# First loads over two queues, first norm ahead of the small rows, seven PSUM banks in slot 0, last expert added by TensorE

## The edit

The first loads are reordered and shared between SyncE's and ScalarE's queues. VectorE norms the first x before it splits Wg, and TensorE turns x before the 46 small rows (biases and the like), which now go into another bank. An Exp on one column stands first on ScalarE. In slot 0 the four banks that the scan uses later (`dtu`, `drive`) join the three `work` banks. The norms of slots 1 to 4 stand at ticks 0, 5, 13 and 15 of slot 0 rather than all at tick 6, and the second spread of slot 0 is issued before the remaining loads. In the last slot the output of the last expert is added by TensorE as it turns the output. All placement tables get other numbers.

```diff
-FIRST_NORMS = 6
+FIRST_NORMS = {1: 0, 2: 5, 3: 13, 4: 15}
-SPREAD_AT = (2, 4, 10)
+SPREAD_AT = (4, 5, 10)
-PAIR_TICKS = {1: (10, 13, 14, 15),
-              2: (0, 2, 5, 5, 6, 6, 7, 8, 9, 11, 14, 14, 14),
+PAIR_TICKS = {1: (11, 13, 15, 15),
+              2: (1, 2, 5, 5, 5, 6, 7, 9, 10, 11, 13, 14, 14),
...
-SETUP_AT = 31
+SETUP_AT = 44
-OUT_AT = {0: (3, 4, 3, 12, 11),
+OUT_AT = {0: (2, 5, 0, 6, 6),
...
-FRONT_AT = {0: (1, (14, 22, 21, 23, 23, 17, 25, 23, 26, 24, 26, 24, 26, 26, 26, 27, 28, 27, 33, 32, 36, 39)),
+FRONT_AT = {0: (1, (14, 22, 22, 24, 23, 14, 25, 23, 26, 24, 27, 25, 27, 31, 31, 31, 33, 32, 38, 37, 41, 44)),
...
+    def ring(use):
+        return use % (WB + 2 * H) if use < USES else use % WB
+    def last_in_ring(use):
+        return max((i for i in range(max(0, use - WB - 2 * H), use) if ring(i) == ring(use)), default=None)
...
+        work += dtu + drive
...
+        def turned(k, j):
+            return (dtu + drive)[j][:, 0:D] if k == K - 1 else bank[:, j * D:(j + 1) * D]
...
             sp.dma_start(x_unit(0), unit_rows(hidden, 0)).then_inc(ld_x[0], 16)
-            (the small rows, bg, Wg; W1 0-3; W2 0-1; W1 4-7; W2 2-3)
+            load_w1(0)
+            sp.dma_start(wg_in, Wg).then_inc(ld_wg, 16)
+            sp.dma_start(bg_sb[:, :], ...).then_inc(ld_wg, 16)
+            (W1 1; W2 0, 1; W1 2, 3; W2 4, 5; after the first spreads: W2 6, 7, the mixer's weights, x of units 3 and 4)
...
                     if k == 0:
+                        spread(k, 1)
                         load_rest()
...
             def adds(k, step):
                 for e in gates_at(k, step):
-                    if e >= 1:
+                    if e >= 1 and (k, e) != (K - 1, E - 1):
                         add_expert(k, e)
...
-            dve.wait_ge(ld_vec, 16 * 7)
-            split(wg_hi[:, :], wg_lo[:, :], wg_in, 0)
             pre_norm(0)
-            dve.wait_ge(cols_turned, 1)
-            v.tensor_copy(cols[:, :], bank[:, 0:ROWS]).then_inc(cols_made, 1)
             for e in range(E):
                 if e == 1:
                     pre_split(0)
+                    dve.wait_ge(ld_wg, 16 * 2)
+                    split(wg_hi[:, :], wg_lo[:, :], wg_in, 1)
+                    dve.wait_ge(cols_turned, 1)
+                    v.tensor_copy(cols[:, :], drive[1][:, 0:ROWS]).then_inc(cols_made, 1)
+                if e == 2:
+                    route_top(0)
                 if e == 3:
-                    route_top(0)
-                if e == 4:
                     route_rest(0)
...
         def _(act):
-            (gamma, beta, a_log loaded here)
-            act.wait_ge(cols_made, 1)
+            (the small rows loaded here: b1, conv_b, dt_b, d_par, b2)
             act.wait_ge(pool_setup, 2)
+            s.activation(warm[:, :], sp_bias[:, 0:1], ACT.Exp)
...
             pre_apply(0)
             x_high(0)
+            (issues W2 2, 3; W1 4-7; x of units 1 and 2)
             softmax_exp(0)
+            act.wait_ge(cols_made, 1)
...
             def turn_out(k):
+                bank_use(applied_o, k + 1)
+                if k == K - 1:
+                    pe.wait_ge(acc_added, ADDS * k + ADDS - 1)
+                    for j in range(tiles(k)):
+                        t_.matmul(turned(k, j), acc[:, j * P:(j + 1) * P], ident[:, :], start=True, stop=False)
+                    pe.wait_ge(gate_done, E * k + E)
+                    for j in range(tiles(k)):
+                        last = t_.matmul(turned(k, j), gated[:, (E - 1) % 2, j * P:(j + 1) * P], ident[:, :],
+                                         start=False, stop=True)
+                    last.then_inc(out_turned, 1)
+                    return
                 pe.wait_ge(acc_added, ADDS * k + ADDS)
-                bank_use(applied_o, k + 1)
...
-            pe.wait_ge(ident_made, 1)
-            pe.wait_ge(ld_vec, 16 * 7)
-            t_.transpose(bank[:, 0:ROWS], rows, ident[0:ROWS, 0:ROWS]).then_inc(cols_turned, 1)
             turn_x(0)
+            pe.wait_ge(ld_vec, 16 * 5)
+            t_.transpose(drive[1][:, 0:ROWS], rows, ident[0:ROWS, 0:ROWS]).then_inc(cols_turned, 1)
+            pe.wait_ge(split_made, 4)
             logits(0)
```

More of the change, by code:

```diff
@@ L43 @@
 TICKS = 16
-PAIR_TICKS = {1: (10, 13, 14, 15),
[6 rows of a table removed]
+PAIR_TICKS = {1: (11, 13, 15, 15),
[6 rows of a table added]
 GAP = {0: 0, 7: 1, 8: 0}
 PRE = ("norm", "rstd", "apply", "turn", "x_hi", "split", "logits", "top", "exp", "rest", "turn_cw", "cw_copy", "spread")
-PRE_AT = {1: (0, (50, 49, 42, 44, 45, 50, 52, 57, 60, 60, 62, 64, 57)),
[5 rows of a table removed]
-SETUP_AT = 31
-OUT = ("turn_out", "norm", "rstd", "apply", "affine")
-OUT_AT = {0: (3, 4, 3, 12, 11),
[L68 to L75, removed]
+PRE_AT = {1: (0, (34, 43, 38, 40, 45, 49, 52, 58, 58, 60, 64, 64, 53)),
[5 rows of a table added]
+SETUP_AT = 44
+OUT = ("turn_out", "norm", "rstd", "apply", "affine")
+OUT_AT = {0: (2, 5, 0, 6, 6),
+          1: (3, 2, 3, 14, 14),
+          2: (3, 8, 12, 12, 13),
+          3: (7, 8, 8, 16, 19),
+          4: (2, 4, 0, 15, 21),
+          5: (9, 12, 5, 29, 35),
+          6: (3, 1, 9, 14, 15),
+          7: (4, 4, 2, 11, 33),
+          8: (17, 40, 25, 49, 50)}
 FRONT = ("stats", "rstd", "apply", "turn", "xm_hi", "xm_lo", "in0", "x0", "in1", "x1", "in2", "z0", "in3", "z1",
          "x_proj", "low", "dt0", "dtr0", "dt1", "dtr1", "sp", "mix")
-FRONT_AT = {0: (1, (14, 22, 21, 23, 23, 17, 25, 23, 26, 24, 26, 24, 26, 26, 26, 27, 28, 27, 33, 32, 36, 39)),
[4 rows of a table removed]
-AFTER = ("proj", "m_add")
[L86 to L99, removed]
+FRONT_AT = {0: (1, (14, 22, 22, 24, 23, 14, 25, 23, 26, 24, 27, 25, 27, 31, 31, 31, 33, 32, 38, 37, 41, 44)),
[4 rows of a table added]
+AFTER = ("proj", "m_add")
+AFTER_AT = {0: (3, (0, 0)),
+            1: (4, (1, 3)),
+            2: (5, (16, 16)),
+            3: (6, (41, 49))}
+GATE_AT = {0: (16, 16),
+           1: (10, 10),
+           2: (15, 16),
+           3: (13, 16),
+           4: (12, 13),
+           5: (12, 13),
+           6: (14, 20),
+           7: (14, 16),
+           8: (4, 5)}
 def wait(eng, sem, value):
@@ L210, in w2_use @@
         return USES * k + ROUND_USES * (e // RE) + RE * M + e % RE
+    def ring(use):
+        return use % (WB + 2 * H) if use < USES else use % WB
+    @lru_cache(None)
+    def last_in_ring(use):
+        return max((i for i in range(max(0, use - WB - 2 * H), use) if ring(i) == ring(use)), default=None)
     with ExitStack() as ctx:
@@ L283, in macaron @@
         sp_bias = sb("sp_bias", [P, 3])
+        warm = sb("warm", [P, 1])
         sp_r = sb("sp_r", [P, H, UT])
@@ L321, in macaron @@
         ld_vec = sem("ld_vec")
+        ld_wg = sem("ld_wg")
         ld_mamba = sem("ld_mamba")
@@ L405, in x_unit, with unit_rows @@
             return xs[:, UNIT_AT[u]:UNIT_AT[u] + UNIT_TILES[u], :]
+        def turned(k, j):
+            return (dtu + drive)[j][:, 0:D] if k == K - 1 else bank[:, j * D:(j + 1) * D]
         block = ctx.enter_context(nc.Block())
+        def unit_rows(t, u):
+            b, at, n = UNITS[u]
+            return t[b, P * at:P * at + P * n].rearrange("(r p) d -> p r d", p=P)
         @block.sync
         def _(sp):
-            def unit_rows(t, u):
-                b, at, n = UNITS[u]
-                return t[b, P * at:P * at + P * n].rearrange("(r p) d -> p r d", p=P)
@@ L415, in _ @@
             sp.dma_start(x_unit(0), unit_rows(hidden, 0)).then_inc(ld_x[0], 16)
[L416 to L434, removed]
@@ L435, in _, with load_w1, load_w2 @@
-            load_w2((0, 1))
-            load_w1((4, 5, 6, 7))
-            load_w2((2, 3))
+            def load_w1(e):
+                sp.dma_start(w1_in[e], W1[e]).then_inc(ld_w1[e], 16)
+            def load_w2(e):
+                sp.dma_start(w2[:, e], W2[e].rearrange("(m p) d -> p m d", p=P)).then_inc(ld_w2[e], 16)
+            load_w1(0)
+            sp.dma_start(wg_in, Wg).then_inc(ld_wg, 16)
+            sp.dma_start(bg_sb[:, :], bg.rearrange("(a e) -> a e", a=1).to_broadcast([P, E])).then_inc(ld_wg, 16)
@@ L439, in load_rest @@
+            load_w1(1)
+            load_w2(0)
+            load_w2(1)
+            load_w1(2)
+            load_w1(3)
+            load_w2(4)
+            load_w2(5)
             def load_rest():
-                load_w2((4, 5, 6, 7))
-                for u in range(1, NU):
-                    load_x(u)
+                load_w2(6)
+                load_w2(7)
                 sp.dma_start(win_in, in_w).then_inc(ld_mamba, 16)
@@ L447, in load_rest @@
                 sp.dma_start(wout_sb[:, :, :], out_w.rearrange("(h p) n -> p h n", p=P)).then_inc(ld_mamba, 16)
+                sp.dma_start(gamma_h[:, :], gamma.rearrange("(a e) -> a e", a=1).to_broadcast([P, D])).then_inc(ld_mamba, 16)
+                sp.dma_start(beta_h[:, :], beta.rearrange("(a e) -> a e", a=1).to_broadcast([P, D])).then_inc(ld_mamba, 16)
```

(56 more changed lines are left out.)

## The program it belongs to

```python
x = hidden                                       # (2, 1024, 128)
x = x + 0.5 * ffn(layernorm(x))
x = x + mamba(layernorm(x))                      # in_proj, conv of 4 taps, scan over 16 states, out_proj
x = x + 0.5 * ffn(layernorm(x))

def ffn(x):                                      # 8 experts, the best 2 of each token, DFF = 512
    w = softmax(x @ Wg + bg)
    top_w, top_idx = top_k(w, 2)                 # normed to sum 1, scattered into cw
    out = 0
    for e in range(8):
        out = out + cw[:, e:e+1] * (gelu(x @ W1[e] + b1[e]) @ W2[e] + b2[e])
    return layernorm(out) * gamma + beta
```

## Baseline

| | before |
|---|---|
| time, median of 3 runs | 645.14 us (640.37 to 645.53) |
| the profiled execution: its time / its span | 644.12 us / 642.3 us |
| PE busy | 527.1 us (82%) |
| DVE busy | 451.0 us (70%) |
| ACT busy | 460.8 us (72%) |
| POOL busy | 409.0 us (64%) |
| PE busy in 0 to 20 / 20 to 40 / 40 to 60 us | 6.79 / 14.27 / 20.00 us |
| DVE busy in 420 to 490 us | 66.79 us of 70 |
| chain that ended last, by engine | PE 30%, DVE 21%, POOL 18%, ACT 15%, issue 12% |

### Profiler output for the unedited kernel

One profiled execution on the slowest core, in us unless ns is written; L12 is line 12 of the kernel. 1 busy time (PEld: TensorE's weight loads), 2 busy tenths in 40 slices (PEclk: granted clock), 3 DMA queues, 4 the chain that ended last, 5 costly groups with the idle time before them and its releaser, 6 DMA issues.

```text
span 642.3 us, 7343 instructions
## 1 busy us (share of the span) xinstructions
PE 527.1 (82%) x1903; PEld 337.9 (53%) x1903; DVE 451.0 (70%) x927; ACT 460.8 (72%) x723; POOL 409.0 (64%) x488
## 2 busy tenths in 40 slices
PE   2879868998997888895987897868987799949992
PEld 2768557555654444554544554525544555546650
DVE  3563048496986849897698999999997698942003
ACT  1547598989995898696799799858784597525630
POOL 1074016685697826989774999696999379920234
PEclk9989878999997998896998998977999599979997
DMA  7531022533351332533422434253344075002010
GB/s 215 143 114 48 11 83 45 149 71 89 69 150 49 58 115 66 164 116 88 124 70 65 151 83 131 67 163 97 106 126 120 1 196 148 1 1 82 19 45 21
DMA packets 39878, 58.75 MB, mean 91 GB/s; under 512 B 3398, under 2 KB 22532, under 8 KB 39836
## 3 DMA queue, kind: packets, MB, share of 16 engines
q1 hardware_dynamic: 39276, 58.14, 32.5%
q10 hardware_dynamic: 560, 0.15, 0.1%
HBM read 56.84 MB, written 1.44 MB: 91 GB/s over the span
## 4 chain that ended last, share of the span: by engine, by line
PE 30%; DVE 21%; POOL 18%; ACT 15%; issue 12%; SPq 2%; DMA 1%; DVEq 0%; POOLq 0%; ACTq 0%
PE work L1177 13%; DVE state L812 4%; DVE drive L817 4%; POOL seen_p L559 4%; POOL y_acc L576 4%; PE work L1141 4%; PE work L1142 3%; PE work L1143 3%; ACT decay L1066 3%; POOL y_acc L572 3%; ACT hid L951 2%; POOL acc L603 1%; DVE dtu L787 1%; ACT L1066 1%; POOL on L613 1%
## 5 line engine op out<-in xcount | busy, mean ns | idle before, releaser
L1177 PE MATMUL work<-hid,w 128*128 128x512 f32 (+1 forms) x576 | 237.8, 560 | 6.7 <-ACT hid L951 6.7
L951 ACT ACTIVATE hid<-work,cols 128x512 f32<-128x512 f32 (+1 forms) x288 | 176.4, 641 | 59.5 <-PE work L1143 57.4
L1177 PEld LDWEIGHTS work<-hid,w 128*128 128x128 f32 x576 | 111.4, 198 | 101.5 <-issue 81.6
L1141 PE MATMUL work<-x_hi,w_hi 128*128 128x512 f32 (+1 forms) x288 | 131.2, 456 | 31.7 <-DVE gated L747 19.7
L603 POOL TENSOR_TENSOR acc<-acc,gated 128x512 f32<-128x512 f32 (+1 forms) x54 | 65.6, 1214 | 78.5 <-DVE gated L747 76.9
L1142 PE MATMUL work<-x_lo,w_hi 128*128 128x512 f32 (+1 forms) x288 | 113.7, 395 | 0.0
L1143 PE MATMUL work<-x_hi,w_lo 128*128 128x512 f32 (+1 forms) x288 | 113.5, 394 | 0.0
L747 DVE SCALAR_TENSOR_TENSOR gated<-work,cols,cwB 128x512 f32<-128x512 f32 (+1 forms) x72 | 48.7, 686 | 81.9 <-PE work L1177 63.0
L559 POOL TENSOR_TENSOR seen_p<-state,bc 128x512 f32<-128x512 f32 (+1 forms) x79 | 83.5, 1057 | 19.8 <-DVE state L812 17.8
L1141 PEld LDWEIGHTS work<-x_hi,w_hi 128*128 128x128 f32 x288 | 59.3, 206 | 61.9 <-DVE gated L747 24.4
L572 POOL TENSOR_TENSOR y_acc<-y_acc,seen 128x512 f32<-128x512 f32 (+1 forms) x75 | 80.9, 1078 | 12.0 <-DVE seen L822 11.2
(11 more groups left out here) (147 smaller groups left out, 668.8 us busy)
## 6 DMA issues: line engine op xcount, KB each, us to landing
bc<-bc_scratch SPq DMA_DIRECT2D x48, 512.0 KB, 4.9
cwB<-gate_scratch SPq DMA_DIRECT2D x28, 512.0 KB, 4.1
bc<-bc_scratch SPq DMA_DIRECT2D x32, 256.0 KB, 4.6
decay<-in_L_ffn_W SPq DMA_DIRECT2D x8, 256.0 KB, 4.4
w<-in_L_ffn_W SPq DMA_DIRECT2D x8, 256.0 KB, 5.6
cwB<-gate_scratch SPq DMA_DIRECT2D x8, 256.0 KB, 4.9
xs<-in_L_attn_hidden_states SPq DMA_DIRECT2D x3, 256.0 KB, 5.2
bc<-in_L_attn_conv_w SPq DMA_DIRECT2D x1, 512.0 KB, 4.7
```

Source lines behind the costliest of these rows:

```text
L951: s.activation(hid[:, e % RE * M + m, 0:w], work[use % WB][:, 0:w], ACT.Gelu, bias=b1_col[:, e * M + m:e * M + m + 1]).then_inc(gelu_done, 1)
L1141: t_.matmul(dst, hi_w, hi_x, start=True, stop=False)
L1177: last = t_.matmul(work[use % WB][:, 0:w], w2[:, e, m, :], hid[:, e % RE * M + m, 0:w], start=m == 0, stop=m == M - 1)
```

## Expected

TensorE was taken to set the pace in slots 0 and 1 and after the last pair, the scan of the pairs in between. Savings of 3.2 + 4.5 + 1.2 = 8.9 us gave a predicted 636 us, range 627 to 645.

## Timing with the edit

Change in run time: -2.9%.

| | before | after |
|---|---|---|
| time, median (4 runs each) | 642.75 us (639.73 to 645.53) | 622.76 us (619.60 to 626.62) |
| ratio after / before | | 0.9705, 95% interval 0.9658 to 0.9751 |
| profiled execution: time / span | 644.12 / 642.3 us | 619.60 / 617.8 us |

The kernel is 3.0% faster, 20 us by the medians. The profiled execution of the changed kernel is the fastest of its four, so the two spans differ by more, 24.5 us.

The account below looks back on a forecast made before the run.

Parts of the forecast that it names:

- the rewritten placements of all slots I count as nothing: All slots: the new placement table numbers were counted as no gain, with some us of spread either way.
- the part that the forecast said paces the kernel in between: Between slots 0 and 1 and the last pair: the scan of the pairs sets the pace, not TensorE.
- The start: Before TensorE's first W1: norm about 1.9 us earlier, 1.28 us table load out of the chain; together 3.2 us.
- Slot 0: TensorE's 5.7 us gate wait: seven banks, earlier second spread and moved norms take back about 4.5 us, an estimate.
- Passing on: From slot 0 to the end: what slot 0 gains should move the whole scan and the end forward.
- The end: Last turn: eight accumulating matmuls, half before the last gate, replace four transposes and GpSimd's 1.27 us addition; saves about 1.2 us.
- The other side: ScalarE's loads delay first gates, placements open about 1 us waiting in seven scan slots: about 651 us; slower by over 1%: 0.08.

## Afterwards

### Why the prediction was right in direction and too small

**The main cause.** The change holds two gains that were measured apart. The changed kernel with the old placement tables (so with the new loads, first norm, second spread, banks, norms of slot 0 and last turn) took 631.97 us against 641.98, 10.0 less; the kernel before with the new tables took 635.35, 6.6 less; together 622.76, 20.0 less than the 642.75 before. The forecast of 8.9 us less is about the size of the first alone.

**The step that failed: "the rewritten placements of all slots I count as nothing".** They alone bring 6.6 us, a third of the whole, and the forecast gave no reason for nothing. They act in the scan of the mixer, the part that the forecast said paces the kernel in between. From its first to its last step VectorE was busy 389.0 us of 462.2 before, and 389.8 us of 451.5 with the new tables alone: the same work, its idle time down from 73.2 to 61.7 us. Its waits in the stretch from unit 2's first scan to unit 3's show it: 6.4 us for the products with W2 ahead of gates and 6.2 us for a copy of ScalarE's went to 0.5 each. The profile before held the sign: VectorE idled in over a tenth of the stretch that the forecast let it pace, in waits for results that came a few microseconds later. That its new order filled these waits is one reading; that mixture work of TensorE was moved out of the scan's way is another, as 31 more matmuls lie ahead of the first scan with the new tables (368 for 337) and TensorE's busy time in the scan fell from 397.7 to 389.6 us. No run parts the two. Single numbers do not do it. Moving one pair of the scan ahead of the softplus's last steps, before which VectorE stood 8.0 us, gained nothing (641.57 against 642.00), as the gate behind then waited 6.2 us for TensorE; with that gate moved too, 2.1 us came (640.07 against 642.21); all new numbers of that slot (slot 3) alone gained 4.6 us there, gave part back in the next, and the time fell by 0.6 us (641.61 against 642.21, ratio 0.9946 to 0.9998). Which numbers together carry the 6.6 us is open.

**The start: 3.2 us forecast, 4.26 measured** (first W1 at 14.42, then 10.16 us). The mechanism, the norm ahead of the last small load and the table load out of the chain, was right. The norm had been put 1.9 us earlier; it began at 3.03 instead of 6.09, 3.1 us earlier, as x itself landed 2.2 us after its issue at 0.72 instead of 3.6. The table load of 1.28 us left the chain as forecast.

**Slot 0: 4.5 us forecast, 7.0 to 8.5 measured.** The mechanism was right, the size too small. The forecast was that seven banks, an earlier second spread and spread-out norms take back 4.5 us of TensorE's wait for gates. From the first W1 to the last gate of slot 0, the first mixture block, it took 40.12 us before and 31.66 after, 8.5 less. Three banks, the second spread behind the loads and the norms at one tick, put back together, delayed the last gate by 7.0 us and the time by 7.0 (629.75 against 622.76). Three banks alone delayed the gate by 2.3 us, and the time by no amount that is clear of the noise (624.01). So most lay in gates that came late. In the kernel before, the second spread stood behind 13 loads in its queue and landed at 38.0 us, and the gate that TensorE waited for began at 38.08; VectorE had been done with the norms since 35.33. The wait itself was sized right: it fell from 5.7 to 1.2 us. What the term left out is TensorE's speed: up to the end of the last gate its idle time fell by 4.4 us (6.8 to 2.4) and its busy time by 4.1 (33.8 to 29.7) for about the same matmuls (179 and 181), as the two windows show (the length, then TensorE's busy time), before and after:

```profile
14.42:55.03 40.61, 33.80 (x179) 30.23 (x179) 25.56 (x92) 22.76 (x46) 13.22 (x22) 0.96 0.39 104
10.16:42.30 32.14, 29.70 (x181) 27.24 (x182) 24.70 (x92) 21.43 (x47) 10.51 (x22) 1.00 0.56 168
```

After the wait of 4.32 us before 38.61 the granted clock of 40 to 45 us was 0.70, and 15 W1 matmuls of 256 columns came every 0.21 us instead of 0.12, some 1.5 us more. At the start of the slot 24 such came every 0.21 us before, and 18 after. By these counts that is some 2 of the 4.1 us, an estimate; the rest was not traced.

**Passing on: right.** What slot 0 gains was to move the whole scan and the end forward. Slot 0 ended 12.7 us earlier in the trace, the first scan came 12.3 us earlier, and with the old tables the start's gain was still there at the end (10.4 us at the first scan, 10.0 in the time).

**The end: 1.2 us forecast, 0.83 measured.** From the start of the last gate to the first statistics it was 2.83 us, then 2.00. The GpSimd addition of 1.27 us left the chain; the four matmuls that add the last gate there take 1.1 us in the chain where four transposes took 0.7. The four others were not done before the last gate but ran beside it, from 605.33 to 606.23 us. With the old tables the same last turn left 2.74 us, so this gain hangs on the tables.

**The other side: small.** It was that load issues on ScalarE delay the first gates and that the new tables open new waits. ScalarE's eight load issues ran from 7.69 to 11.74 us. The first softmax's input was ready at 10.92 and the Exp ran at 11.78, 0.9 us later. No new waiting of 1 us in every scan slot came; one stretch, from unit 3's first scan to unit 4's, became longer by 4.6 us.

### What to carry to other kernels

When a diff rewrites the order of an engine's stream, price it: take the engine's idle time inside the stretch that it bounds, list the waits that end it, and give the rewritten order a part of that, with a range, instead of nothing. Here 11.5 of 73.2 us came back. Moving one item moved the wait to the next line here; moving what stood behind it as well gained 2 us, and only the tables as a whole gained 6.6. And a load or a spread that something early waits for has to be issued ahead of the bulk, not only be small.

### What the runs showed of the hardware

A wait of TensorE was followed by a slower clock. In the kernel before, the timeline around the gate wait:

```profile
38.61 0.38 PE L1141 MATMUL work<-x_hi,w_hi 128*128 128x256 f32 x1 [4.32 <-DVE gated L747]
38.83 0.28 PE L1142 MATMUL work<-x_lo,w_hi 128*128 128x256 f32 x1
38.96 0.28 PE L1143 MATMUL work<-x_hi,w_lo 128*128 128x256 f32 x1
39.08 0.32 PE L1141 MATMUL work<-x_hi,w_hi 128*128 128x256 f32 x1
39.23 0.28 PE L1142 MATMUL work<-x_lo,w_hi 128*128 128x256 f32 x1
39.34 0.28 PE L1143 MATMUL work<-x_hi,w_lo 128*128 128x256 f32 x1
39.63 0.58 PE L1141 MATMUL work<-x_hi,w_hi 128*128 128x256 f32 x1
40.01 0.41 PE L1142 MATMUL work<-x_lo,w_hi 128*128 128x256 f32 x1
40.22 0.41 PE L1143 MATMUL work<-x_hi,w_lo 128*128 128x256 f32 x1
```

The first matmuls after the wait mostly come 0.11 to 0.15 us from start to start, those from 39.63 on 0.21 or more. In the changed kernel the same follows an idle time of 8.18 us that ended at 85.66 (0.21 from there, granted clock 0.77 from 80 to 100 us); none followed the wait of 1.2 us that ended at 22.37. With three banks, the late spread and the norms at one tick put back, a wait of 2.83 us ended at 32.91, and there too the W1s came every 0.21 us, at a granted clock of 0.76 from 30 to 35 us. The Trainium skill, page "TensorE: Matmul & The Clock Gate", section "What's actually happening", has a gate with two levels, 1.2 and 2.4 GHz, set by how busy TensorE has lately been; the two spacings agree, nearly one to two. The column of the granted clock does not show all of it: the first W1s came every 0.21 us in both kernels (14.42 to 21.57 us before, 10.16 to 13.93 after), where it reads 1.00.

The same program ran at different mean clocks, and its time went with them (which leads is not shown): the changed kernel's four runs had 0.942, 0.934, 0.927 and 0.919 and took 619.60, 620.55, 624.97 and 626.62 us. That spread of 7 us is as large as the tables' gain, so a term of a few microseconds is better read from stretches of the trace than from two single times.

Loads from two queues shared what there was. From 0 to 20 us they moved 217 GB/s instead of 173, but a 256 KB W1 issued by ScalarE's queue landed after 6.5 us and one issued by SyncE's after 4.8 (4.4 before), and the first spread could follow the store of the gates after 2.54 us instead of 1.32. That store was issued at 15.85 us, beside the loads; in the run with three banks, where it was issued at 17.02 with the same loads, it was 1.32 again. The Trainium skill, page "Trainium Kernel Development and Optimization", section "Key Constraints", says that DMAs of all queues run on the same 16 engines, and that issuing from several saves issue time only; the later landings agree.
